# Third norm's statistics from the covariance of its inputs, 1024-column output operations, and a new load order

## The edit

1. Third norm's statistics. The 64 products and 64 bn_stats are gone. Each relu'd tile of h2 is shifted by a constant per channel (the greater of beta and 0), transposed by TensorE, split into high and low parts, and multiplied by itself into one 128 x 128 covariance in PSUM. The channel sums come from the accumulator of the ReLU. Mean and variance of the 256 outputs are then computed from w3, the sums and the covariance.
2. Output. TensorE fills two banks for one item (32 items, not 64); VectorE and ScalarE work on 1024 columns per operation; outputs go where the x1 of the unit before stood, so all eight x1 units have a place and the output tiles aren't reused. All low parts of h2 are made by GpSimd.
3. Load order and places. For the last three subimages x loads, scatter and raw loads are reordered, and the last one gets a `raw2` tile. The softmax of the last pair ends one step earlier.
4. Waits between layers. The first norm no longer waits for the x1 stores; the wait stands behind its parameters.
5. 26 matmuls whose result isn't used (`warm`) stand around the averages of the second norm.

```diff
@@ SyncE, last three subimages
             spill(PAIRS - 1, 0)
-            load_v()
             for pt in (2, 3):
                 load_xq(DRAIN, pt)
-            for pt in range(4):
+            load_v()
+            for pt in range(2):
                 load_xq(DRAIN + 1, pt)
             store_y(DRAIN - 1)
             scatter(PAIRS - 1)
+            for pt in range(2, 4):
+                load_xq(DRAIN + 1, pt)
             for h in range(2):
                 load_raw(DRAIN + 1, h)
+            for h in range(2):
+                load_raw(DRAIN + 2, h)
             store_y(DRAIN)
-            for h in range(2):
-                for pt in (2 * h, 2 * h + 1):
-                    load_xq(DRAIN + 2, pt)
-                load_raw(DRAIN + 2, h)
...
-            for u in range(X1_SLOTS):
+            for u in range(5):
                 load_x1(u)
+            sp.wait_ge(c2_done, 16)
+            load_x1(5)
+            sp.wait_ge(hT_ps, 16)
+            sp.wait_ge(h2_lo_done, 8)
+            load_x1(6)
+            sp.wait_ge(sums_ps, 1)
+            sp.wait_ge(bn_dve, BN3_READ)
+            load_x1(7)
             for u in range(8):
                 store_out(sp, u)
-                if u + X1_SLOTS < 8:
-                    load_x1(u + X1_SLOTS)
@@ ScalarE
-                act.activation(y[:, i, :], y[:, i, :], ACT.Relu, bias=shift[:, 1:2], scale=scale[:, 1:2]).then_inc(relu2, 1)
-                act.wait_ge(relu2, i + 1)
-                copy(h2_hi[:, i, :], y[:, i, :]).then_inc(h2_hi_done, 1)
+                act.activation(y[:, i, :], y[:, i, :], ACT.Relu, bias=shift[:, 1:2], scale=scale[:, 1:2],
+                               accum_out=sums[:, i:i + 1]).then_inc(relu2, 1)
+                if i:
+                    for k in (2 * i - 2, 2 * i - 1):
+                        hT_hi(k)
@@ TensorE
+            pe.wait_ge(c2_copied, 12)
+            warm(10)
             average(BN2_MEAN, 0)
             average(BN2_VAR, 4)
...
+            warm(16)
...
+            def gram(k):
+
+                pe.wait_ge(hT_hi_done, k + 1)
+                pe.wait_ge(hT_lo_done, k + 1)
+                for t in range(4):
+                    mm = pe.matmul(ps[:, 2, 0:2 * P], hT[:, k % 2, t, 0:P], hT[:, k % 2, t, :], start=(k, t) == (0, 0), stop=(k, t) == (15, 3))
+                mm.then_inc(gram_done, 1)
+
+            for k in range(16):
+                hT_of(k)
+                if k >= 2:
+                    gram(k - 2)
@@ VectorE
             dve.wait_ge(y1_stat, 2 * STEPS)
-            dve.wait_ge(x1_stored[0], 16 * STEPS)
-            dve.wait_ge(x1_stored[1], 16 * STEPS)
             link(dve.bn_aggr(mv[0:MID1, 0:2], stats1[:, :, :].rearrange("p k e -> p (k e)")))
...
-            for k in range(64):
-                dve.wait_ge(c3_done, k + 1)
-                dve.bn_stats(stats3[:, k % 2, k // 2, :], ps[:, k % 8, :]).then_inc(c3_stat, 1)
...
+            for i in range(8):
+                dve.wait_ge(relu2, i + 1)
+                dve.tensor_scalar(y[:, i, :], y[:, i, :], gm[:, 2:3], None, ALU.subtract).then_inc(centered, 1)
+                dve.wait_ge(centered, 2 * i + 1)
+                dve.tensor_copy(h2_hi[:, i, :], y[:, i, :]).then_inc(centered, 1)
+                if i:
+                    for k in (2 * i - 2, 2 * i - 1):
+                        hT_lo(k)
...
+            for m in range(32):
+                u, h, a = m // 4, (m // 2) % 2, m % 2
...
+                part = x1_place(u)[:, 2 * a:2 * a + 2, h * HALF:(h + 1) * HALF]
+                dve.scalar_tensor_tensor(out=part, in0=f_banks(m), scalar=scale[:, 2 + cb:3 + cb], in1=part,
                                          op0=ALU.mult, op1=ALU.add).then_inc(f_added, 1)
```

More of the change, by code:

```diff
@@ L30 @@
 EPS = 1e-5
-H2_DVE = 2
-X1_SLOTS = 6
 PAIRS = 2 * B
@@ L152, in build @@
         xbuf = sb(l0, "xbuf", [P, XBUFS, XLEN])
+        l0e = ExitStack()
+        gap = sb(l0e, "gap", [P, C])
+        raw2 = sb(l0e, "raw2", [P, 4, PXB])
+        l0e.close()
         pairs2 = sb(l0, "pairs2", [P, 4 * 8 * JN * 4])
@@ L199, in build @@
         y = sb(l1, "y", [P, 8, SPX])
-        v2_hi = sb(l1, "v2_hi", [P, 6, P], F32R)
-        v2_lo = sb(l1, "v2_lo", [P, 6, P], F32R)
         v3_hi = sb(l1, "v3_hi", [P, 2, C], F32R)
         v3_lo = sb(l1, "v3_lo", [P, 2, C], F32R)
-        v3raw = sb(l1, "v3raw", [P, CB, 2, MID1])
-        v2raw = sb(l1, "v2raw", [MID1, 2, MID1 * 9])
         stats = sb(l1, "stats", [P, 16, 6])
+        sums = sb(l1, "sums", [P, 8])
+        gm = sb(l1, "gm", [P, 16])
         mv = sb(l1, "mv", [P, 16])
@@ L220, in build, with x1_place, out_place @@
         l0d.close()
[L221 to L229, removed]
-        l1.close()
-        outs = [y[:, 4 * k:4 * k + 4, :].rearrange("p i e -> p (i e)").rearrange("p (r c) -> p r c", c=W) for k in range(2)]
+        h1s = ExitStack()
+        h1_hi = sb(h1s, "h1_hi", [P, B, 2, SH + 1, SW + 2], F32R)
+        h1_lo = sb(h1s, "h1_lo", [P, B, 2, SH + 1, SW + 2], F32R)
+        v3raw = sb(h1s, "v3raw", [P, CB, 2, MID1])
+        vraw = ExitStack()
+        v2raw = sb(vraw, "v2raw", [P, 2, MID1 * 9])
+        vraw.close()
+        vT = sb(h1s, "vT", [P, C])
+        cov = sb(h1s, "cov", [P, P])
+        quad = sb(h1s, "quad", [P, C])
+        rest = sb(h1s, "rest", [P, 2 * MID1 * 9 - 2 * C - P])
+        v2_hi = sb(h1s, "v2_hi", [P, 6, P], F32R)
+        v2_lo = sb(h1s, "v2_lo", [P, 6, P], F32R)
+        h1s.close()
+        h2_hi = sb(l1, "h2_hi", [P, 8, SPX], F32R)
+        h2_lo = sb(l1, "h2_lo", [P, 8, SPX], F32R)
+        x1in = sb(l1, "x1in", [P, 7, 4, SPX])
+        hT = sb(l1, "hT", [P, 2, 4, 2 * P], F32R)
+        l1.close()
+        def x1_place(u):
+            return y[:, 4:8, :] if u == 6 else x1in[:, (2, 3, 4, 5, 6, 1, None, 0)[u], :, :]
+        def out_place(u):
+            place = x1_place(u - 1) if u else y[:, 0:4, :]
+            return place.rearrange("p i e -> p (i e)").rearrange("p (r c) -> p r c", c=W)
         zeroed, consts, masked = sem("zeroed"), sem("consts"), sem("masked")
@@ L262, in build @@
         relu1, h1_hi_done, h1_lo_done = sem("relu1"), sem("h1_hi_done"), sem("h1_lo_done")
-        relu2, h2_hi_done, h2_lo_done, h2_lo_pool = sem("relu2"), sem("h2_hi_done"), sem("h2_lo_done"), sem("h2_lo_pool")
+        relu2, h2_lo_done = sem("relu2"), sem("h2_lo_done")
         c2_done, c2_copied, c2_stat = sem("c2_done"), sem("c2_copied"), sem("c2_stat")
-        c3_done, c3_stat = sem("c3_done"), sem("c3_stat")
+        vT_done, center_done, cov_zero, centered = sem("vT_done"), sem("center_done"), sem("cov_zero"), sem("centered")
+        hT_ps, hT_hi_done, hT_lo_done, gram_done = sem("hT_ps"), sem("hT_hi_done"), sem("hT_lo_done"), sem("gram_done")
+        quad_ps, sums_ps = sem("quad_ps"), sem("sums_ps")
         f_done, f_added, f_out = sem("f_done"), sem("f_added"), sem("f_out")
-        x1_back = [sem(f"x1_back{k}") for k in range(X1_SLOTS)]
-        out_stored = [sem("out_stored0"), sem("out_stored1")]
+        x1_back = [sem(f"x1_back{u}") for u in range(8)]
+        out_stored = sem("out_stored")
         block = top.enter_context(nc.Block())
@@ L361, in wait_xT, with hT_bank, f_banks, raw_of @@
                 eng.wait_ge(unit_done, len(UNITS) * (before // NT) + last_unit(before % NT) + 1)
+        def hT_bank(k):
+            return ps[:, (0, 1, 4, 5)[k % 4], :]
+        def f_banks(m):
+            at = (0, 4, 6, 2)[m % 4]
+            return ps[:, at:at + 2, :]
         def late(g, h):
             return 2 * g + h >= 2 * DRAIN - 1
+        def raw_of(g, t):
+            if g == STEPS - 1:
+                return raw2[:, t, :] if t < 4 else raw[:, t - 4, :]
+            return raw[:, t, :]
         def second(g, h):
@@ L551, in load_raw @@
                 sp.wait_ge(scattered, 64 * (g // 2 + 1))
-                if g:
-                    sp.wait_ge(bt_done, NT * (g - 1) + (5 if h == 0 else NT))
-                else:
-                    sp.wait_ge(chunk_done, 1)
+                if g == STEPS - 1:
+                    sp.wait_ge(chunk_done, NCHUNK)
+                    if h == 1:
+                        sp.wait_ge(bt_done, NT * (g - 1) + 5)
+                    place = raw2[:, :, :] if h == 0 else raw[:, 0:4, :]
+                else:
+                    if g:
+                        sp.wait_ge(bt_done, NT * (g - 1) + (5 if h == 0 else NT))
+                    else:
+                        sp.wait_ge(chunk_done, 1)
+                    place = raw[:, 4 * h:4 * h + 4, :]
                 src = bass.AP(tensor=bands.tensor, offset=(8 * h + g % 2) * TSTRIDE,
                               ap=[[PXSTRIDE, P], [2 * TSTRIDE, 4], [1, PXB]])
-                sp.dma_start(raw[:, 4 * h:4 * h + 4, :], src).then_inc(raw_loaded[h], 16)
+                sp.dma_start(place, src).then_inc(raw2_loaded if g == STEPS - 1 and h == 0 else raw_loaded[h], 16)
             def store_y(g):
@@ L641, in _ @@
                 sp.wait_ge(y1_stored[h], 16 * STEPS // 2)
-            for u in range(X1_SLOTS):
```

(175 more changed lines are left out.)

32 lines of the change are left out of this document (16 added, 16 removed).

## The computation

```python
x = _L0_conv_ref(x, ...)                      # 4 x 256 x 64 x 64
h = relu(_bn_train(_conv(x, w1, 1, 0), g1, b1))   # 256 -> 64 channels, 1x1
h = relu(_bn_train(_conv(h, w2, 1, 1), g2, b2))   # 64 -> 64, 3x3
h = _bn_train(_conv(h, w3, 1, 0), g3, b3)         # 64 -> 256, 1x1
return relu(h + x)
# _bn_train: mean, var over (0, 2, 3); gamma * (x - mean) * rsqrt(var + 1e-5) + beta
```

## Baseline

| what | value |
|---|---|
| runs, median (lowest to highest) | 945.7 us (945.27 to 946.4) |
| profiled execution, its own time | 945.85 us |
| its span in the trace | 943.8 us |
| PE busy | 830.9 us (88%) |
| DVE busy | 662.8 us (70%) |
| ACT busy | 375.6 us (40%) |
| DMA, mean over the span | 172 GB/s |
| HBM read, written | 102.63 MB, 53.18 MB |

### One profiled run, no edit

One profiled execution on the slowest core, in us unless ns is written; L12 is line 12 of the kernel. 1 busy time (PEld: TensorE's weight loads), 2 busy tenths in 40 slices (PEclk: granted clock), 3 DMA queues, 4 the chain that ended last, 5 costly groups with the idle time before them and its releaser, 6 DMA issues.

```text
span 943.8 us, 13884 instructions
## 1 busy us (share of the span) xinstructions
PE 830.9 (88%) x5084; PEld 782.5 (83%) x5084; DVE 662.8 (70%) x915; ACT 375.6 (40%) x655; POOL 343.6 (36%) x273
## 2 busy tenths in 40 slices
PE   5987986999999989999998998999758399969992
PEld 5987986999989989998998998999647277758881
DVE  4786886776787698687778769765745572169993
ACT  1332112343344334434344433443435592170358
POOL 3757583473365256237326525621000100032000
PEclk9999998999999999999999999999879799979996
DMA  9800508769786895976988686593999890000299
GB/s 270 275 1 1 102 13 208 145 165 238 154 217 144 183 194 149 237 141 170 227 160 221 137 190 153 137 229 95 241 257 267 257 399 2 0 1 1 87 404 399
DMA packets 261611, 162.13 MB, mean 172 GB/s; under 512 B 203769, under 2 KB 244714, under 8 KB 258986
## 3 DMA queue, kind: packets, MB, share of 16 engines
q1 hardware_dynamic: 252842, 144.48, 60.2%
q10 hardware_dynamic: 8704, 16.78, 6.0%
HBM read 102.63 MB, written 53.18 MB: 165 GB/s over the span
## 4 chain that ended last, share of the span: by engine, by line
PE 57%; DVE 18%; issue 6%; ACT 6%; DMA 5%; SPq 4%; POOL 3%; ACTq 0%; DVEq 0%; POOLq 0%
PE ps L978 16%; PE ps L980 15%; PE ps L979 15%; DVE stats L1586 4%; PE ps L1045 4%; DVE x1in L1598 3%; PE ps L1058 3%; PE ps L1093 2%; ACT y L970 2%; DMA raw<-bands 2%; DVE whole L1299 2%; DVE wsum L1272 2%; DVE wpart L1272 2%; DMA bands<-wide 1%; PE ps L1003 1%
## 5 line engine op out<-in xcount | busy, mean ns | idle before, releaser
L978 PE MATMUL ps<-w_hi,ring 128*128 128x336 f32 x832 | 277.9, 334 | 10.3 <-DVE me L1379 3.9
L687 POOL TENSOR_TENSOR ring<-whole,ring 128x576 fp32r<-128x576 f32 x112 | 171.5, 1534 | 285.9 <-ACT ring L773 285.9
L980 PE MATMUL ps<-w_hi,ring 128*128 128x336 f32 x832 | 264.9, 318 | 0.0
L979 PE MATMUL ps<-w_lo,ring 128*128 128x336 f32 x832 | 263.9, 317 | 0.0
L978 PEld LDWEIGHTS ps<-w_hi,ring 128*128 128x128 f32 x832 | 159.5, 192 | 11.3 <-issue 11.3
L979 PEld LDWEIGHTS ps<-w_lo,ring 128*128 128x128 f32 x832 | 159.2, 191 | 0.0
L980 PEld LDWEIGHTS ps<-w_hi,ring 128*128 128x128 f32 x832 | 158.4, 190 | 0.0
L773 ACT ACTIVATE ring<-whole 128x576 fp32r<-128x576 f32 x112 | 87.2, 780 | 91.6 <-POOL whole L682 51.2
L773 ACT ACTIVATE band_hi<-ps 128x320 fp32r<-128x320 f32 (+1 forms) x128 | 53.3, 418 | 157.5 <-PE ps L1045 150.8
L978 PE MATMUL ps<-band_hi,xT_hi 128*128 128x224 f32 (+2 forms) x320 | 96.0, 300 | 17.1 <-DVE band_lo L1232 9.3
L978 PE MATMUL ps<-h_hi,v_hi 128*128 128x512 f32 x224 | 90.5, 404 | 13.6 <-DVE h_lo L1232 13.6
(11 more groups left out here) (130 smaller groups left out, 1366.0 us busy)
## 6 DMA issues: line engine op xcount, KB each, us to landing
xq<-in_x SPq DMA_DIRECT2D x128, 256.0 KB, 5.5
raw<-bands SPq DMA_DIRECT2D x32, 768.0 KB, 7.3
xbuf<-in_x SPq DMA_DIRECT2D x16, 1024.0 KB, 8.8
x_dram<-x ACTq DMA_DIRECT2D x32, 512.0 KB, 4.7
x1in<-x_dram SPq DMA_DIRECT2D x8, 2048.0 KB, 16.1
out<-y SPq DMA_DIRECT2D x16, 1024.0 KB, 4.4
bands<-wide SPq DMA_DIRECT2D x32, 398.0 KB, 6.1
w1raw<-in_L_conv_w SPq DMA_DIRECT2D x2, 3136.0 KB, 12.6
```

Of the source, the lines that this page charges most:

```text
L687: pool.tensor_tensor(split(k, 1), positions(whole[:, k % TBUFS, :], 0, 2), split(k, 0).bitcast(F32), ALU.subtract).then_inc(sig_lo_done, 1)
L978: pe.matmul(dst, l_hi, r_hi_, start=first, stop=False, **kw)
L979: pe.matmul(dst, l_hi, r_lo_, start=False, stop=False, **kw)
L980: return pe.matmul(dst, l_lo, r_hi_, start=False, stop=last, **kw)
```

## Timing with the edit

The edit saved 3.6% of the run time.

The changed kernel takes 910.19 us (median of 4 runs, 909.73 to 911.35), against 945.49 us for the kernel before beside it: a ratio of 0.9635, with a 95% interval of 0.9609 to 0.966, or 34.5 us of 945. The profiled execution's span fell from 943.8 to 909.1 us, 34.7 us, so the two traces can be laid side by side.

A forecast was written before the change was run, and what follows sets the result against it. The prediction took three places on the path to the end: third norm (15 us), output stage (9) and upstream (8). 945.7 - 15 - 9 - 8 = 913.7, say 913 us, with a range of 902 to 926.

The forecast's parts named there:

- a cheaper loop: Third norm: covariance loop replaces 42.2 us of bn_stats; additions start about 38 us behind 833.25 rather than 53, gain 15.
- The way that the forecast feared: Covariance loop serial across three engines, 7 us a tile, output stage still DMA-bound: about 950 us; chance of slower 0.03.
- The loop's size: Covariance loop: VectorE 2.6 to 3.8 us a tile; eight tiles 21 to 30 us, with filling and emptying some 31.
- The serial end: After the covariance loop: covariance, two small products, sums and parameters as a serial chain of about 7 us.
- the output stage before: First output addition to end: 57.2 us at full DMA share; forecast 48 us with TensorE needing 43, gain 9.
- Upstream: Before the second norm: dropped x1 store wait and earlier scatter and last raw load, together 8 us.
- The dropped wait for the x1 stores: Upstream: the wait of 4.25 us for the x1 stores leaves the chain.
- The load order: Upstream: scatter and last raw load come earlier, the 2.6 us gap at 722 being one part; taken as 4 us.

## Looking back

### Why the prediction was right

The forecast of 913 us within 902 to 926 held the 910.2 us. Its steps:

- That the second pass of products and bn_stats would go and a cheaper loop take its place: right, and the largest part. From the second norm's ReLU to the first output addition went from 53.4 to 39.5 us (forecast 38). With the double pass put back alone the kernel took 922.6 us, 12.7 us more by the ratios, and that stretch was 53.0 us again. The way that the forecast feared, a loop whose steps run one after another at 7 us a tile, didn't come.
- The loop's size was forecast as 2.6 to 3.8 us a tile, and the sum took the upper end, some 31 us for the loop. It was 3.75 us in the steady tiles and 32 us in all, but the reason was not in the forecast: VectorE's subtraction of 1024 columns, 0.75 us alone, took 1.9 us because GpSimd was working on SBUF at the same time. With GpSimd's subtractions left out (and with them the low part of h2 in the output, so this is a measurement and no usable kernel) the tile took 2.9 us, the stretch 32.5 us and the kernel 903.8 us. That the forecast of 38 us held is in part luck: the upper end had room for a cost that it didn't know of. The serial end, forecast at 7 us, took 7.5 (853.76 to 861.24).
- That the output stage before was bound by 21 MB of DMA traffic (16.8 MB of stores and 4.2 MB of x1 loads between them), and would then be bound by TensorE: right. It was forecast at 48 us and took 47.9, after 57.2. With only the last two x1 loads put back between the stores the stage took 58.7 us and the kernel 922.0, 12.2 us more by the ratios and 10.8 in the stage of the trace. The forecast gave this stage 9 us; measured alone it is worth more, because without the early loads the rest of the change leaves the stage 1.5 us longer than it was. Wider operations and new places brought no time by themselves; the places brought the room in which all eight x1 units can be loaded ahead of the stores. The last of them was still issued only at 859.60 us, 1.6 us before the first addition, but the first store followed at 865.01, so most of it ran where DMA had nothing else to do.
- Upstream the mis-sized term: forecast 8 us, 12.4 in the two traces. The dropped wait for the x1 stores was taken at its DMA time, 4.25 us; it gave 5.3 between the two traces, and 4.1 of this came back in the trace when the wait alone was restored (kernel 914.5 us, 5.0 more by the ratios). The other 1.3 us was a small VectorE operation, 1.47 us long before and 0.17 after, which before ended as GpSimd's memsets ended (749.49 and 749.47 us); the changed kernel makes those memsets earlier or later. That these held it up is argued from the ends, it was not run alone. The mis-sized terms of the forecast are thus this wait and the load order.
- The load order was taken at 4 us because DMA is nearly full there; the traces gave 7.1, and the old order, with its places and its later end of the softmax, put back alone 4.5 us by the ratios (915.3 us), with 5.4 us more in the trace from one projection to the next in the last subimages, 14.5 against 9.1. The forecast missed that the new order also loads 2 MB less: two subimages share their x rows and these are now loaded once (120 loads of 256 KB, not 128; HBM read 100.53 MB, not 102.63). How much of the 4.5 us is bytes, how much order and how much the `raw2` place or the earlier softmax stays open.
- Not forecast: about 1 us was lost again in the second convolution, where the first twelve matmuls ran at half clock, 0.43 us apart rather than 0.245, and only the first six before. Why is open.

The main cause of the outcome is thus double, and each half was shown by undoing it: the statistics' extra pass over the products, 42 us of bn_stats, replaced by a loop of 32 us on VectorE with a chain of 7.5 us (12.7 us), and 4.2 MB of x1 loads moved from between the stores of the DMA-bound output stage into time when DMA was idle (12.2 us). The load order (4.5) and the x1 store wait (5.0) make the rest; each is known to 3 to 3.5 us. The four sum to 34.4 of 34.5 us, closer than they are known. The matmuls that keep TensorE busy around the second norm's averages weren't tested apart, but the kernel with the double pass put back has them too: its third convolution began at clock 1.00 where before it began at 0.50, and the stretch from ReLU to first addition was 53.0 us against 53.4. There they gave 0.4 us at most, as far as two traces tell.

### What to carry to other kernels

Look at the DMA share in the stage that ends the kernel: if it is at 1 to the last microsecond, every load that could have been made earlier is paid in full, whatever the engines do, and room for an early load is worth more than quicker operations. Here 4.2 MB, 9.9 us at 425 GB/s, cost 10.8 us in the trace. A second pass over the data for statistics can be replaced by second moments of the inputs when the layer is linear; size the replacement by the engine that carries its splitting work, here VectorE, not by TensorE. And before work is handed to GpSimd to free VectorE, add up what it does to VectorE's operations that run beside it.

### What the runs showed of the hardware

In these traces a float32 subtraction of a scalar, a product with a scalar or a copy to float32r, between SBUF tensors and with one tensor as input, was held until GpSimd's work ended when it met GpSimd at work. Two columns were held like 1024, but one column was not. Timelines of VectorE, first the kernel after, where GpSimd's last subtraction runs from 850.63 to 853.00 us:

```profile
851.85 0.21 DVE L1709 TENSOR_SCALAR gm<-gm 128x1 f32<-128x1 f32 x1
852.10 0.93 DVE L1710 TENSOR_SCALAR gm<-gm 128x2 f32<-128x2 f32 x1
```

then the kernel without GpSimd's subtractions:

```profile
845.61 0.21 DVE L1702 TENSOR_SCALAR gm<-gm 128x1 f32<-128x1 f32 x1
845.86 0.17 DVE L1703 TENSOR_SCALAR gm<-gm 128x2 f32<-128x2 f32 x1
```

Two elements a partition took 0.93 us in one and 0.17 in the other; one element took 0.21 in both. The kernel before has such a row beside GpSimd's memsets, after its first norm:

```profile
748.02 1.47 DVE L1542 TENSOR_SCALAR mv<-mv 128x2 f32<-128x2 f32 x1
748.31 1.16 POOL L763 MEMSET h_lo<- 128x264 f32 x2
```

It was recorded as begun at 748.02 us, ahead of GpSimd's last two memsets (second row), and ended with them, at 749.49 and 749.47 us. Here it waited through more than one instruction of GpSimd; why isn't shown.

The float32 to float32r copy of 1024 columns took 0.69 us as a rule and 2.72 us once, ending 0.55 us after a GpSimd subtraction that had begun before it (824.77 + 2.79 = 827.56 and 828.11). That subtraction was itself longer than the usual 2.38 us, and it had begun while a centring of VectorE (824.61, 0.75 us) was running; that this one held GpSimd is argued from the lengths. VectorE's subtraction with one input in PSUM was not touched: 1.28 us for two of 512 columns in both kernels, though in the kernel after GpSimd worked beside it.

The Trainium skill, "SBUF — State Buffer", section "Who interferes with whom", states this as an exclusive lock on a pair of ports that VectorE and GpSimd share: copy, cast and tensor_scalar can run in a mode that needs the pair, whichever engine issued first keeps it for the whole instruction, and the other fully blocks. The traces agree for the centring: 1.89 us is the 1.34 us left of GpSimd's instruction (847.93 to 849.27) plus 0.55 us.

Stores of 1 MB and loads of 2 MB together ran at 422 to 428 GB/s while the queue was full (880 to 910 us with the late x1 loads), which is the pace to divide a last stage's bytes by; the first ten microseconds from the first store (863 to 873) stayed below it, at 337 GB/s.
